# Decoder layer on one core: a fourth GpSimd pair of state-times-C products, shared C rows, joint norms, and u made one round ahead

## The chip, the cores and the metric

The kernel runs on one core of a Trainium2 chip. The metric is device time in microseconds of one launch. Besides the times there is a profile of one execution: what each engine did and when. The engines are named PE (TensorE, the matrix engine; PEld is its weight load), DVE (VectorE), ACT (ScalarE), POOL (GpSimd) and SP (SyncE, which here issues every DMA).

## What is computed

One decoder layer over x of shape (128, 64, 128): a selective state-space block, cross attention to a second sequence, a small feed-forward chain, each followed by a residual sum and a layer norm. The part that fills the time is the state-space block:

```python
dt = jax.nn.softplus(ts @ W_dt + b_dt)
A = -jnp.exp(A_log)
dA = jnp.exp(dt[..., None] * A)
dBu = dt[..., None] * Bmat[:, :, None, :] * h[..., None]
# step: state = Ai * state + dBui ; y = einsum('bhd,bd->bh', state, Ci)
y = _ssm(dA, dBu, C)
y = (y + h * D) * jax.nn.silu(gate)
x = _layernorm(x + y @ W_out)                        # first norm
x = _layernorm(x + _L0_xattn_ref(x, ctx, ctx, ...))  # 16 heads of 8, masked softmax; second norm
x = _layernorm(x + jnp.tanh(x @ W1 @ W2 @ W3 + b))   # third norm
```

There are 256 channels with 16 states each, for 8192 positions, all in float32. So the scan works on 16 times as many elements as the rest, and the products dBu and state times C are as large as the scan itself.

## The kernel before

**Tiling and rounds.** The batch is cut into 16 groups of 8 sequences (512 positions in a row of the free dimension). A round k works on group k in the state-space block (kind "S"), and beside it on the later stages of groups k-1, k-2 and k-3 (kinds T, U and V) and on the projections of group k+1 and k+2 (A and B). So round 2 to round 13 or so hold all kinds; the first and the last rounds hold fewer. `PIECES` lists at which of the 16 steps of a round each matmul piece stands.

**Steps.** A round has 16 steps n. A step covers four states of two channel blocks: 128 partitions times 1024 elements. Steps 0 to 7 belong to the first 128 channels ("half 0"), steps 8 to 15 to the others ("half 1"). A step is made of

- on ACT, two exponentials (`exp_da`, L701) into two PSUM banks, each of which waits until DVE's scan of the step before has read its bank;
- on POOL, one product `dbu_of` (L1208), u times B, 128x1024, into one of three buffers;
- on DVE, two scans (L1023), which read both;
- the state times C. For most steps DVE does it (`times_c`, L1030) with C spread by a PE matmul into a PSUM bank; for the pairs of steps in `POOL_PAIRS` = (0, 4, 6), that is steps 0, 1, 8, 9, 12 and 13, POOL does it (L1218) with C rows that a DMA has spread over the partitions (`c_rep`, two buffers used in turn);
- on PE, matmuls that sum the states of a pair into y.

**What sets the order.** Each engine has its own list, written out by hand, and goes through it in order; it waits on semaphores and never overtakes. On POOL the product of step n+1 stands at step n, so POOL is at most three products ahead of the scans. Between these stand the small operations: dt (`step_size`, L1223), u = dt times h (`step_input`, L1228), the residual sum of the feed-forward part (`add_ffn`, L1233) and `inverse_deviation`, four operations on 128x4 elements, for each of three norms (L1190 to L1198). The product of step 0 of the next round, which I call the first product of that round, is the last item on POOL's list for a round.

**Through DRAM and back.** u and dt are needed with each channel repeated over partitions. POOL makes u and dt (128x512 for each half), SP stores them to DRAM (`dt_rows`, `u_rows`), and reads them back spread over 128x4x512 (`spread_channels`: four DMAs of 256 KB each for `dt_rep` and for `u_rep`, for one half). B and C rows are spread in the same way (`spread_states`: four DMAs of 64 KB). For half 1 of a group this is done in its own round, for half 0 near the end of the round before. The first product of a half waits for all four `u_rep` DMAs of it, and the first exponential for `dt_rep`.

Of the kernel before, what the change touches and what calls it, by code (L numbers as in the profile page):

```python
# [6 lines left out]
def decoder_layer(nc, t, out_dram):  # L7
# [3 lines left out]
    B, S, D = t["x"].shape  # L11
# [33 lines left out]
    POOL_PAIRS = (0, 4, 6)  # L45
# [98 lines left out]
    with ctx:  # L144
# [13 lines left out]
        mhalf = sb("mhalf", [P, NP])  # L158
# [35 lines left out]
        c_rep = sb("c_rep", [P, 2, R])  # L194
# [92 lines left out]
        def _(sp):  # L287
# [46 lines left out]
            def load_c(i, group):  # L334

                use = group * len(POOL_PAIRS) + i
                wait(sp, cs_pool, (use - 1) * 2)
                spread_states(c_rep[:, use % 2, :], NS + N4 * (POOL_PAIRS[i] % NQ), group, c_loaded[use % 2])

# [5 lines left out]
            for k in range(-2, G + 3):  # L345
                kk = kinds(k)
                nxt = (k + 1) % 2
                if "S" in kk:

                    wait(sp, dbu_ready, k * STEPS)  # L350
                    for q in (2, 3):
                        spread_states(b_rep[:, q, :], N4 * q, k, b_loaded[q])
                if "A" in kk and k + 2 < G:
                    sp.wait_ge(bank_read[bank_of("xtr", k - 1)], read("xtr", k - 1))
                    sp.dma_start(x_in[:, :, :], x_rows[k + 2]).then_inc(x_loaded, 16)
                if "V" in kk:
# [11 lines left out]
                if "S" in kk:  # L368
                    if "T" in kk:
                        sp.wait_ge(bank_read[bank_of("outp", k)], read("outp", k))  # L370
                    sp.dma_start(x_res[:, :, :], x_rows[k]).then_inc(xres_loaded, 16)

                    sp.wait_ge(dt_ready, k * NH2 + 2)
                    sp.dma_start(dt_rows[k % 2, 1], dt[:, 1, :]).then_inc(dt_stored, 16)
                    sp.wait_ge(u_ready, k * NH2 + 2)
                    sp.dma_start(u_rows[k % 2, 1], u[:, 1, :]).then_inc(u_stored, 16)
                    wait(sp, exp_ready, k * STEPS * 2)
                    sp.wait_ge(dt_stored, (k + 1) * NH2 * 16)
                    spread_channels(dt_rep, dt_rows, k, 1, dt_loaded)
                    sp.wait_ge(u_stored, (k + 1) * NH2 * 16)  # L380
                    spread_channels(u_rep, u_rows, k, 1, u_loaded)
                    for i in range(1, len(POOL_PAIRS)):
                        load_c(i, k)
# [916 lines left out]
```

## Time and profile before

| | before |
|---|---|
| median of 3 runs | 1211.76 us (1211.44 to 1215.53) |
| the profiled execution, its own time | 1211.91 us |
| its span, first to last instruction | 1210.1 us |
| DVE busy | 1088.8 us (90%) |
| POOL busy | 997.8 us (82%) |
| PE busy | 943.0 us (78%) |
| ACT busy | 786.6 us (65%) |
| DMA, mean rate | 114 GB/s |

The profiled execution's own time is 1.8 us more than its span, and it lies within the runs. Busy time is the sum of an engine's instructions; on DVE and POOL each instruction begins a little before the one ahead of it has ended, so what an instruction costs in a row of them is the distance from start to start, not its length. A row of the timeline gives the start, the length (of all that it merges), the engine, the line, what is written and read, and in brackets the idle time ahead of it with what ended that.

### The profile page before, as it was taken

How to read it: one execution, taken by the hardware profiler on the slowest of the kernel's cores; microseconds unless marked ns; L12 is line 12 of the kernel's file. 1: busy time of each engine (PE TensorE's matmuls, PEld its weight loads, DVE VectorE, ACT ScalarE, POOL GpSimd, SP SyncE). 2: the span in 40 equal slices, each digit the busy share in tenths (PEclk: the TensorE clock that was granted, in tenths of full speed). 3: DMA queues.
4: the chain of work that ended last, by engine and by line, in shares of the span. 5: the costliest groups of instructions: out<-in, count | busy, mean ns of one | idle time of the engine just before them, and what ended most of it. 6: DMA issues, size and time to landing. Idle time of an engine off the chain costs nothing. (4 is left out here: it accounts for less than half of the span.)

```text
span 1210.1 us, 18891 instructions
## 1 busy us (share of the span) xinstructions
PE 943.0 (78%) x6380; PEld 455.3 (38%) x6380; DVE 1088.8 (90%) x1530; ACT 786.6 (65%) x1307; POOL 997.8 (82%) x636
## 2 busy tenths in 40 slices
PE   4466688787878888797879878887887878777783
PEld 2212234344433444343434434443443344333342
DVE  3487899999999999999999999999999999999962
ACT  2454666758576675857677676767767685765643
POOL 2589798997979799797989889797989979798912
PEclk9778799888888989888998979889998888988897
DMA  4646564453646545464655535465653535465000
GB/s 98 139 107 155 117 150 123 101 122 83 142 116 159 123 104 127 98 135 100 160 122 133 121 93 127 92 161 119 154 125 100 123 83 136 116 150 121 1 18 19
DMA packets 124882, 138.38 MB, mean 114 GB/s; under 512 B 34449, under 2 KB 68722, under 8 KB 124786
## 3 DMA queue, kind: packets, MB, share of 16 engines
q1 hardware_dynamic: 124786, 137.17, 48.2%
q8 instruction: 52, 0.85, 0.3%
q14 instruction: 44, 0.36, 0.1%
HBM read 110.89 MB, written 22.02 MB: 110 GB/s over the span
## 5 line engine op out<-in xcount | busy, mean ns | idle before, releaser
L1208 POOL TENSOR_TENSOR dbu<-u_rep,b_rep 128x1024 f32<-128x1024 f32 x256 | 600.0, 2361 | 37.7 <-DMA u_rep<-u_rows 32.0
L1023 DVE TENSOR_TENSOR_SCAN st<-ps,dbu 128x512 f32<-128x512 f32 x512 | 594.2, 1205 | 23.1 <-POOL dbu L1208 19.4
L701 ACT ACTIVATE ps<-dt_rep,a_rep 128x504 f32<-128x504 f32 x512 | 343.2, 682 | 183.9 <-DVE st L1023 180.0
L1218 POOL TENSOR_TENSOR st<-st,c_rep 128x1024 f32<-128x1024 f32 x96 | 226.7, 2361 | 33.1 <-DVE st L1023 33.1
L512 PE MATMUL ps<-st,ysel 128*32 128x512 f32 x1024 | 165.3, 724 | 93.4 <-DVE st L1030 72.1
L1030 DVE TENSOR_TENSOR st<-st,ps 128x1024 f32<-128x1024 f32 x160 | 194.5, 1215 | 4.4 <-PE ps L631 2.6
L534 PE MATMUL ps<-xTp,w_conv 128*128 128x512 f32 x256 | 139.9, 676 | 0.0
L715 ACT ACTIVATE pr<-pr 128x1024 f32<-128x1024 f32 x64 | 67.5, 1055 | 95.5 <-DVE pr L999 95.5
L482 PE MATMUL ps<-ident,pr 128*128 128x128 f32 x512 | 83.6, 317 | 49.3 <-ACT pr L715 49.3
L631 PE MATMUL ps<-ssp,selc 96*128 96x512 f32 x160 | 85.9, 619 | 34.1 <-DVE st L1030 34.1
L482 PEld LDWEIGHTS ps<-ident,pr 128*128 128x128 f32 x512 | 68.4, 164 | 96.4 <-issue 95.6
L495 PEld LDWEIGHTS ps<-v_bd,prT 128*64 128x64 f32 x2048 | 65.0, 138 | 52.4 <-issue 42.4
L992 DVE TENSOR_REDUCE nmax<-ps 128x16 f32<-128x1024 f32 x64 | 77.2, 1207 | 4.4 <-PE ps L474 4.1
L1190 POOL TENSOR_TENSOR rstd<-mv,eps 128x4 f32<-128x4 f32 x48 | 9.8, 204 | 85.6 <-DVE mv L976 85.6
L512 PEld LDWEIGHTS ps<-st,ysel 128*32 128x32 f32 x1024 | 21.5, 115 | 155.0 <-DVE st L1030 80.8
L999 DVE TENSOR_TENSOR pr<-ps,nmax 128x1024 f32<-128x1024 f32 x64 | 78.0, 1219 | 1.7
L474 PE MATMUL ps<-k_bd,qT 64*64 64x512 f32 x512 | 74.2, 653 | 0.0
L692 ACT ACTIVATE prT<-ps 128x512 f32<-128x512 f32 x128 | 69.0, 590 | 7.5 <-PE ps L482 6.8
L495 PE MATMUL ps<-v_bd,prT 128*64 128x18 f32 x2048 | 71.3, 212 | 2.7 <-ACT prT L692 2.7
L534 PEld LDWEIGHTS ps<-xTp,w_conv 128*128 128x128 f32 x256 | 53.7, 214 | 49.3 <-issue 47.9
L1223 POOL TENSOR_TENSOR dt<-dt,za 128x512 f32<-128x512 f32 x32 | 40.9, 1278 | 23.5 <-ACT za L742 23.5
L707 ACT ACTIVATE x<-r,rstd 128x128 f32<-128x128 f32 x128 | 52.3, 479 | 10.7 <-POOL rstd L1198 10.7
(126 smaller groups left out, 1292.9 us busy)
## 6 DMA issues: line engine op xcount, KB each, us to landing
dt_rep<-dt_rows SPq DMA_DIRECT2D x128, 256.0 KB, 4.7
u_rep<-u_rows SPq DMA_DIRECT2D x128, 256.0 KB, 7.8
b_rep<-bc_rows SPq DMA_DIRECT2D x256, 64.0 KB, 4.5
c_rep<-bc_rows SPq DMA_DIRECT2D x192, 64.0 KB, 7.3
dt_rows<-dt SPq DMA_DIRECT2D x32, 256.0 KB, 2.3
u_rows<-u SPq DMA_DIRECT2D x32, 256.0 KB, 2.0
x_in<-in_x_dram SPq DMA_DIRECT2D x16, 256.0 KB, 4.3
ctx_in<-in_ctx_dram SPq DMA_DIRECT2D x16, 256.0 KB, 3.1
```

The costliest lines, as they stand in the source:

```text
L482: last = nc.tensor.transpose(bank[:, c * P:(c + 1) * P], pr[:, j // 2 % 2, j % 2, c * P:(c + 1) * P], ident[:, :])
L495: last = mm(bank[b * S:(b + 1) * S, c * 2 * VW:(c + 1) * 2 * VW], src[:, (c % 4) * P + b * S:(c % 4) * P + (b + 1) * S], v_bd[:, 2 * i + b ...
L512: last = mm(ps[j * C32:(j + 1) * C32, Y_BANK, :], ysel[:, :], st[:, states(group, n), c * R:(c + 1) * R], start=False, stop=q == NQ - 1, s ...
L534: last = mm(ps[:, bank_of(name, k), :], w_conv[:, tap, c * P:(c + 1) * P], xTp[:, par if c == 0 else nxt, :, tap:tap + S], start=False, st ...
L631: mm(ps[:, C_BANK, :], selc[:, step_of(n)[1], :], ssp[0:SSP, par, :], start=True, stop=True).then_inc(c_ready, 1)
L701: A(batches(da[:, c, :])[:, :, 1:], batches(dt_rep[:, first + c, :])[:, :, 1:], ACT.Exp, scale=a_rep[:, first + c, q:q + 1]).then_inc(exp_ ...
L992: V.tensor_reduce(nmax[:, i % 2, :], src, AX.X, ALU.max, negate=True).then_inc(max_ready, 1)
L999: V.tensor_tensor(pr[:, i % 2, :, :].rearrange("p c (h s) -> p (c h) s", s=S), src, nmax[:, i % 2, :].unsqueeze(2).to_broadcast([P, H, S]) ...
L1023: V.tensor_tensor_scan(st[:, states(k, n), c * R:(c + 1) * R], da[:, c, :], dbu[:, (k * STEPS + n) % NDB, c * R:(c + 1) * R], 0.0, ALU.mul ...
L1030: V.tensor_tensor(both, both, ps[:, C_BANK, :].unsqueeze(1).to_broadcast([P, 2, R]), ALU.mult).then_inc(cs_ready, 1)
L1208: Q.tensor_tensor(dbu[:, (group * STEPS + n) % NDB, :].rearrange("p (c r) -> p c r", c=2), u_rep[:, first:first + 2, :], b_rep[:, q, :].un ...
L1218: Q.tensor_tensor(both, both, c_rep[:, use % 2, :].unsqueeze(1).to_broadcast([P, 2, R]), ALU.mult).then_inc(cs_pool, 1)
```

## The change

- `POOL_PAIRS` becomes (0, 2, 4, 6): steps 4 and 5 get their product with C on POOL, on DVE they lose it. On PE the matmul that spreads C for that pair goes.
- `c_rep` holds one place for each of the two sets of four states that POOL's pairs use (`C_PLACES`), and both halves use the same rows; a round loads 2 places (8 DMAs) where it loaded 3 (12 DMAs).
- The second norm of one group and the third norm of another are taken together on POOL at step 6 (128x8 elements), where they were two chains of four operations at steps 6 and 15. For this the statistics of the third norm move on DVE from step 13 to step 4 of the next round, and its scaling on ACT from step 0 to step 9; the last rounds take them apart as before.
- dt and u of half 1 are made in the round before, together with those of half 0: POOL's list has dt 0 at step 10, u 0 at step 11, dt 1 at step 12, add_ffn at step 13 and u 1 at step 14.
- SP's list follows: both dt rows are stored, one after the other, then u of half 0, then `dt_rep`, B rows 0 and `u_rep` of half 0; after that u of half 1, the next B rows, C rows and the ctx load. `dt_rep` and `u_rep` of half 1 are loaded in the round itself after the keys. The output store moves behind the store of the B and C rows.

The core of the diff:

```diff
-    POOL_PAIRS = (0, 4, 6)
+    POOL_PAIRS = (0, 2, 4, 6)
+
+    C_PLACES = sorted({pair % NQ for pair in POOL_PAIRS})
...
                 if "S" in kk:
+                    wait(sp, exp_ready, k * STEPS * 2)
+                    sp.wait_ge(dt_stored[1], (k + 1) * 16)
+                    spread_channels(dt_rep, dt_rows, k, 1, dt_loaded)
+                    sp.wait_ge(u_stored[1], (k + 1) * 16)
+                    spread_channels(u_rep, u_rows, k, 1, u_loaded)
...
+                if "A" in kk:
+
+                    for c in range(NH2):
+                        sp.wait_ge(dt_ready, (k + 1) * NH2 + 1 + c)
+                        sp.dma_start(dt_rows[nxt, c], dt[:, c, :]).then_inc(dt_stored[c], 16)
+                    sp.wait_ge(u_ready, (k + 1) * NH2 + 1)
+                    sp.dma_start(u_rows[nxt, 0], u[:, 0, :]).then_inc(u_stored[0], 16)
+                    wait(sp, exp_ready, (k * STEPS + HALF) * 2)
+                    sp.wait_ge(dt_stored[0], (k + 2) * 16)
+                    spread_channels(dt_rep, dt_rows, k + 1, 0, dt_loaded)
+                    wait(sp, dbu_ready, k * STEPS + HALF + 2)
                     sp.wait_ge(bc_stored, (k + 2) * 16)
+                    spread_states(b_rep[:, 0, :], 0, k + 1, b_loaded[0])
+                    sp.wait_ge(u_stored[0], (k + 2) * 16)
+                    spread_channels(u_rep, u_rows, k + 1, 0, u_loaded)
+                    sp.wait_ge(u_ready, (k + 1) * NH2 + 2)
+                    sp.dma_start(u_rows[nxt, 1], u[:, 1, :]).then_inc(u_stored[1], 16)
+                    wait(sp, dbu_ready, k * STEPS + HALF + 4)
+                    spread_states(b_rep[:, 1, :], N4, k + 1, b_loaded[1])
                     load_c(0, k + 1)
...
-                    if "S" in kk and n == 2:
-                        step_size(1, k)
-                    if "S" in kk and n == 3:
-                        step_input(1, k)
-                    if "A" in kk and n == 10:
-                        step_size(0, k + 1)
-                    if "A" in kk and n == 11:
-                        step_input(0, k + 1)
-                    if "U" in kk and n == 12:
+                        second_norm("V" in kk)
+                    if "A" in kk and n in (10, 12):
+                        step_size(n // 2 - 5, k + 1)
+                    if "A" in kk and n in (11, 14):
+                        step_input(n // 14, k + 1)
+                    if "U" in kk and n == 13:
                         add_ffn()
-                    if "U" in kk and n == 15:
-                        inverse_deviation(2, k - 2)
                     if "A" in kk and n == 15:
                         dbu_of(0, k + 1)
```

POOL's list from the product with C of step 9 to the first product of the next round, in the kernel before (`dbu` is the product with B, `st<-st,c_rep` the product with C):

```order
L1218 TENSOR_TENSOR st<-st,c_rep 128x1024
L1223 TENSOR_TENSOR dt<-dt,za 128x512
L1208 TENSOR_TENSOR dbu<-u_rep,b_rep 128x1024
L1228 TENSOR_TENSOR u<-dt,h 128x512
L1208 TENSOR_TENSOR dbu<-u_rep,b_rep 128x1024
L1233 TENSOR_TENSOR f<-x,f 128x512
L1208 TENSOR_TENSOR dbu<-u_rep,b_rep 128x1024
L1218 TENSOR_TENSOR st<-st,c_rep 128x1024
L1208 TENSOR_TENSOR dbu<-u_rep,b_rep 128x1024
L1218 TENSOR_TENSOR st<-st,c_rep 128x1024
L1190 TENSOR_TENSOR rstd<-mv,eps 128x4
```

and the same stretch of the changed kernel:

```order
L1251 TENSOR_TENSOR st<-st,c_rep 128x1024
L1256 TENSOR_TENSOR dt<-dt,za 128x512
L1241 TENSOR_TENSOR dbu<-u_rep,b_rep 128x1024
L1261 TENSOR_TENSOR u<-dt,h 128x512
L1241 TENSOR_TENSOR dbu<-u_rep,b_rep 128x1024
L1256 TENSOR_TENSOR dt<-dt,za 128x512
L1241 TENSOR_TENSOR dbu<-u_rep,b_rep 128x1024
L1251 TENSOR_TENSOR st<-st,c_rep 128x1024
L1266 TENSOR_TENSOR f<-x,f 128x512
L1241 TENSOR_TENSOR dbu<-u_rep,b_rep 128x1024
L1251 TENSOR_TENSOR st<-st,c_rep 128x1024
L1261 TENSOR_TENSOR u<-dt,h 128x512
```

A second dt and a second u have come in, and the chain of four small operations behind it has gone. SP's list over the same part of the round, before (one row may stand for several DMAs):

```order
L396 DMA dt_rows<-dt 128x512
L399 DMA u_rows<-u 128x512
L332 DMA dt_rep<-dt_rows 32x4x512 x4
L332 DMA u_rep<-u_rows 32x4x512 x4
L324 DMA b_rep<-bc_rows 32x512 x12
L355 DMA x_in<-in_x_dram 128x4x128
```

and in the changed kernel:

```order
L390 DMA dt_rows<-dt 128x512 x2
L392 DMA u_rows<-u 128x512
L335 DMA dt_rep<-dt_rows 32x4x512 x4
L327 DMA b_rep<-bc_rows 32x512 x4
L335 DMA u_rep<-u_rows 32x4x512 x4
L402 DMA u_rows<-u 128x512
L327 DMA b_rep<-bc_rows 32x512 x4
L327 DMA c_rep<-bc_rows 32x512 x4
L408 DMA ctx_in<-in_ctx_dram 128x4x128
```

The store of the second dt now stands ahead of the store of u and of both spreads, and four B DMAs stand between the spreads.

## Rows read from the trace of the kernel before

**Rows 1.** The page, parts 1 and 5: busy time; lines with length and idle time.

```profile
PE 943.0 (78%) x6380; PEld 455.3 (38%) x6380; DVE 1088.8 (90%) x1530; ACT 786.6 (65%) x1307; POOL 997.8 (82%) x636
L1208 POOL TENSOR_TENSOR dbu<-u_rep,b_rep 128x1024 f32<-128x1024 f32 x256 | 600.0, 2361 | 37.7 <-DMA u_rep<-u_rows 32.0
L1023 DVE TENSOR_TENSOR_SCAN st<-ps,dbu 128x512 f32<-128x512 f32 x512 | 594.2, 1205 | 23.1 <-POOL dbu L1208 19.4
```

**Rows 2.** Timeline of DVE: the first scans of rounds 0, 1, 8, 9, 15.

```profile
48.23 6.95 DVE L1023 TENSOR_TENSOR_SCAN st<-ps,dbu 128x512 f32<-128x512 f32 x6 [1.54 <-POOL dbu L1208]
...
112.27 2.34 DVE L1023 TENSOR_TENSOR_SCAN st<-ps,dbu 128x512 f32<-128x512 f32 x2 [3.09 <-POOL dbu L1208]
...
598.99 2.34 DVE L1023 TENSOR_TENSOR_SCAN st<-ps,dbu 128x512 f32<-128x512 f32 x2 [0.34 <-POOL dbu L1208]
...
667.86 2.34 DVE L1023 TENSOR_TENSOR_SCAN st<-ps,dbu 128x512 f32<-128x512 f32 x2 [0.69 <-POOL dbu L1208]
...
1085.56 2.34 DVE L1023 TENSOR_TENSOR_SCAN st<-ps,dbu 128x512 f32<-128x512 f32 x2 [0.98 <-POOL dbu L1208]
```

**Rows 3.** Timeline of DVE in round 8: steps 4, 5, 8 and 13.

```profile
620.13 1.22 DVE L1030 TENSOR_TENSOR st<-st,ps 128x1024 f32<-128x1024 f32 x1
621.26 2.33 DVE L1023 TENSOR_TENSOR_SCAN st<-ps,dbu 128x512 f32<-128x512 f32 x2
...
636.25 2.33 DVE L1023 TENSOR_TENSOR_SCAN st<-ps,dbu 128x512 f32<-128x512 f32 x2
...
655.54 0.85 DVE L972 BATCH_NORM_STATS2 stats<-f 128x6 f32<-128x128 f32 x4
...
656.72 1.19 DVE L992 TENSOR_REDUCE nmax<-ps 128x16 f32<-128x1024 f32 x1
```

**Rows 4.** Timeline of POOL, second part of round 8, to round 9's first product.

```profile
638.65 2.36 POOL L1218 TENSOR_TENSOR st<-st,c_rep 128x1024 f32<-128x1024 f32 x1 [2.14 <-DVE st L1023]
...
645.61 1.27 POOL L1223 TENSOR_TENSOR dt<-dt,za 128x512 f32<-128x512 f32 x1
646.85 2.36 POOL L1208 TENSOR_TENSOR dbu<-u_rep,b_rep 128x1024 f32<-128x1024 f32 x1
...
663.20 0.21 POOL L1190 TENSOR_TENSOR rstd<-mv,eps 128x4 f32<-128x4 f32 x1
...
665.35 6.99 POOL L1208 TENSOR_TENSOR dbu<-u_rep,b_rep 128x1024 f32<-128x1024 f32 x3 [0.29 <-DMA u_rep<-u_rows]
```

**Rows 5.** Timeline of SP's DMA queue in round 8 (start, time of issuing them).

```profile
599.61 11.64 SPq L342 DMA_DIRECT2D k_bd<-kT  x16
...
617.47 1.82 SPq L332 DMA_DIRECT2D dt_rep<-dt_rows  x4
...
649.87 0.42 SPq L396 DMA_DIRECT2D dt_rows<-dt  x1
...
652.27 1.76 SPq L332 DMA_DIRECT2D dt_rep<-dt_rows  x4
654.07 1.85 SPq L332 DMA_DIRECT2D u_rep<-u_rows  x4
```

**Rows 6.** Timelines of SP and POOL: other spreads and the products that waited.

```profile
33.78 1.78 SPq L332 DMA_DIRECT2D dt_rep<-dt_rows  x4
...
45.78 6.97 POOL L1208 TENSOR_TENSOR dbu<-u_rep,b_rep 128x1024 f32<-128x1024 f32 x3 [12.71 <-DMA u_rep<-u_rows]
...
629.52 4.67 POOL L1208 TENSOR_TENSOR dbu<-u_rep,b_rep 128x1024 f32<-128x1024 f32 x2 [0.36 <-DMA u_rep<-u_rows]
```

**Rows 7.** The tile u_rep, 590 to 670 us: issue to landing of one DMA.

```profile
DMA to landing us min/median/max: 6.5/8.0/9.8
```

**Rows 8.** DMA view, 652 to 666 us: the queue's packets, MB, share of engines; totals.

```profile
DMA packets 1733, 2.95 MB, mean 211 GB/s; under 512 B 300, under 2 KB 300, under 8 KB 1732
...
q1 hardware_dynamic: 1732, 2.93, 97.3%
```

**Rows 9.** Timeline of DVE in round 7, step 5: the gate waits.

```profile
554.77 0.69 DVE L980 SCALAR_TENSOR_TENSOR sg<-th,ps 128x512 f32<-128x512 f32 x1 [1.47 <-ACT th L769]
```

More of the change, by code:

```diff
@@ L234, in decoder_layer @@
         kbd_loaded = sem("kbd_loaded")
-        bc_stored, dt_stored, u_stored = sem("bc_stored"), sem("dt_stored"), sem("u_stored")
+        bc_stored, dt_stored, u_stored = (sem("bc_stored"), [sem(f"dt_half{i}_stored") for i in range(NH2)],
+                                           [sem(f"u_half{i}_stored") for i in range(NH2)])
         b_loaded = [sem(f"b{q}_loaded") for q in range(NQ)]
-        c_loaded = [sem(f"c{i}_loaded") for i in range(2)]
+        c_loaded = [sem(f"c{i}_loaded") for i in C_PLACES]
         dt_loaded = [sem(f"dt_half{i}_loaded") for i in range(NH2)]
@@ L332, in spread_channels, with load_c @@
                     sp.dma_start(dst[i * C32:(i + 1) * C32, half * N4:(half + 1) * N4, :], src).then_inc(loaded[half], 16)
[L334 to L338, printed above, removed]
+            def load_c(place, group):
+                q = C_PLACES[place]
+                last = max(pair for pair in POOL_PAIRS if pair % NQ == q)
+                if group > 0:
+                    sp.wait_ge(cs_pool, (group - 1) * POOL_STEPS + products(2 * last + 2, True))
+                spread_states(c_rep[:, place, :], NS + N4 * q, group, c_loaded[place])
             def load_keys(first):
@@ L371, in _ @@
                     sp.dma_start(x_res[:, :, :], x_rows[k]).then_inc(xres_loaded, 16)
[L373 to L383, printed above, removed]
                 if "A" in kk:
@@ L704, in normalise @@
                 def normalise(w, group, src, dst, done):
-                    act.wait_ge(rstd_ready[w], group + 1)
+                    if w < 2:
+                        act.wait_ge(rstd_ready[w], group + 1)
+                    elif group < G - 3:
+                        act.wait_ge(rstd_ready[1], group + 2)
+                    else:
+                        act.wait_ge(rstd_ready[2], group - (G - 3) + 1)
                     for i in range(NP):
-                        last = A(dst[:, i, :], src[:, i, :], ACT.Identity, bias=rstd[:, w, 3, i:i + 1],
-                                 scale=rstd[:, w, 1, i:i + 1])
+                        last = A(dst[:, i, :], src[:, i, :], ACT.Identity, bias=rstd[:, 3, w, i:i + 1],
+                                 scale=rstd[:, 1, w, i:i + 1])
                     last.then_inc(done, 1)
@@ L754, in pieces_a @@
                         wait(act, u_ready, (k + 1) * NH2)
-                        wait(act, dt_stored, (k + 1) * NH2 * 16)
+                        for c in range(NH2):
+                            wait(act, dt_stored[c], (k + 1) * 16)
                         softplus_in(0)
@@ L865, in iteration @@
                         exp_da(m)
-                    if "V" in kk and m == 0:
+                    if "V" in kk and m == 9:
                         third_norm(k - 3)
@@ L1145, in iteration @@
                         scan(n)
+                    if "V" in kk:
+                        first_v(n)
                     if "U" in kk:
```

102 lines of the change are left out of this document (53 added, 49 removed).

## The prediction, made before the changed kernel ran

> **What bounds the kernel now.** I read the page first, then the timelines of DVE, POOL and SP over one full round, then what POOL's longest waits end on. The page has two engines near the top, DVE at 90% and POOL at 82% [rows 1], and says who waits for whom between them: POOL's products with B wait for the DMA of u_rep (32.0 of 37.7 us), and the scans wait for POOL's products (19.4 of 23.1 us). An average does not say which of the two sets the length of a round, so I followed round 8. It runs from the first scan at 598.99 to the first scan of round 9 at 667.86, 68.9 us [rows 2]. Its scans of step 8 end at 636.25 + 2.33 = 638.58 [rows 3]. POOL's product with C of step 8 had waited 2.14 us for just that and starts at 638.65 [rows 4]. From there POOL has no gap up to 663.20, does one norm, and waits 0.29 us for u_rep before the first product of round 9 at 665.35; the scan follows 2.51 us later, having waited 0.69 us for it. So a round is a chain of three links: **DVE's first half (39.7 us to the start of that product with C), POOL's second half (26.7 us, its end tied with a DMA landing), and the first product (2.5 us)**. The reader is to see that the fullest engine, DVE, is not the bound in the second half, and that the spread of u lands with no slack. Rounds 1 to 14 take (1085.56 - 112.27) / 14 = 69.5 us each [rows 2]. The excess over round 8 is largely a wait of 1.47 us for a gate's tanh that some rounds have at step 5 [rows 9].
>
> **First link: DVE, steps 0 to 8.** Two products with C leave. One costs 621.26 - 620.13 = 1.13 us from start to start, so -2.26. The statistics of the third norm come into this half; they cost 656.72 - 655.54 = 1.18 us [rows 3]. Together -1.08: 39.66 becomes 38.58. POOL's two added products there cost it 2.32 each (three operations from 638.65 to 645.61 [rows 4]), but dt and u of half 1 leave this half (2 x 1.24, 646.85 - 645.61), and 2.14 us of waiting stand before the product with C of step 8. I cost them at nothing. At step 5 the gate is asked for at the same time as before (-1.13 + 1.18), and PE has one spreading matmul less ahead of it, so I drop the 1.47 us wait. If it stays in a third of the rounds, it costs 7 us.
>
> **Second link: POOL and SP.** POOL's own list from that product with C to the first product was 663.20 - 638.65 = 24.55 us plus the norm. The norm goes, a dt and a u come in: 24.55 + 2 x 1.24 = 27.0 us. By POOL alone the round would be 38.58 + 27.0 + 2.51 = 68.1 us, 1.4 us less than now.
>
> But the load of u_rep starts later. SP stores both dt rows before u of half 0, so everything behind stands until the dt of half 1 is done. Call that moment T. From the product with C of step 8, POOL has three big operations (6.96), dt 0 (1.24), one (2.32), u 0 (1.24), one (2.32) and dt 1 (1.24): T = 15.3 us after it. Then SP issues two stores, four dt_rep, four B and four u_rep at 0.46 us each (four took 1.82 [rows 5]): dt_rep starts at T + 0.9, u_rep at T + 4.6, its last DMA at T + 6.0. How long until u_rep has landed is read where a product waited for it. From the first dt_rep issue to the product it took 45.78 - 33.78 = 12.0 us and 629.52 - 617.47 = 12.05 us [rows 5, 6], and 665.35 - 652.27 = 13.1 us in round 8 [rows 4, 5]. The queue is full in that time: 97.3% of 16 engines' time at 211 GB/s [rows 8]. So the four B DMAs that now stand between the spreads (4 x 64 KB = 262 kB) add 262 / 211 = 1.2 us. I take 12.05 + 1.2 after T + 0.9, that is **T + 14.2**. POOL gets to the first product at 27.0 - 15.3 = T + 11.7. So it **waits 2.5 us in every round**. The bounds: not before the last u_rep DMA plus the shortest issue-to-landing time, T + 6.0 + 6.5 = T + 12.5 (wait 0.8) [rows 7]; not after 13.1 + 1.2 + 0.9 = T + 15.2 (wait 3.5). The middle is nearest to two of three measured spreads. That wait is not hidden: DVE's second half ends before POOL's, and the first scan can't begin without the product.
>
> The Trainium skill, page "DMA: Bandwidth & Descriptors", section "Specifications", puts the limit of HBM for one core at about 358 GB/s. By that rate the spread would take some 5 us less, an estimate, and no wait would be left. The full queue at 211 GB/s in these rows speaks against it; by the page the sum would be that of the first rival below.
>
> **Half 1's spread** moves behind the keys, without a wait of its own. From u 1 (done at T + 11.7) SP has 23 issues (u, B 1, C, ctx, B 2 and 3, C, x_in), 10.6 us, then the keys, 11.64 us [rows 5]: dt_rep starts at T + 34.0. The new round's first scan is at T + 14.2 + 2.5 = T + 16.7, so that is 17.3 us into the round; before it was 617.47 - 598.99 = 18.5. u_rep lands 12.05 later, 29.4 us into the round, where the product took it at 30.5 [rows 2, 6]. That is tight but no later, and the 2.14 us before the product with C cover it. The B 1 rows are issued by T + 14.1; POOL asks for them two products after T + 14.2. The third norm's scaling at ACT's step 9 delays exponentials by some 1.6 us in a half in which DVE idles: nothing.
>
> **The sum.** New round: 38.58 + 15.3 + 14.2 + 2.51 = 70.6 us against 69.5, +1.1; 14 rounds, **+15.1**. Before round 0 the spread starts one dt later (1.24) and has B inside (1.2): **+2.7** with the issue. Round 0 (112.27 - 48.23 = 64.0 [rows 2]): 15 products, 34.8, less 2.5 up to the product with C, then 15.3 + 14.2 + 2.5 = 64.3, **+0.3**. Round 15 has no next spread; DVE sets it and loses two products with C, **-2.3**. Behind it the third norm's statistics now stand ahead of the row maximum, between 0 and 1.18, and DVE waits there a little: **+0.4**. Sum +16.2: span 1226.3, own time 1228.1 with the 1.8 us around the span. The profiled execution (1211.91) stands at the median, so I predict **1228 us**, 1.3% slower.
>
> **Rivals.**
>
> *The spread lands in time.* If the loads ran faster than now, POOL's list would be the second link: 68.1 us a round, -1.4 x 14 = -20, round 0 about -3, the last -2: 1188 us. For it speaks that POOL loses a norm and DVE two products, against it that the same spread already ended POOL's waits in three places with 12 to 13 us. Chance 0.14. It is also what the page's rate would give.
>
> *The spread lands at its early bound, or DVE's first half gives more back than two products* (its waits for PE at the round's start vanish, since PE catches up while the first scan waits). With the wait at 0.8 to 1.7 us a round is 68.9 to 69.8: 1202 to 1216 us. Chance 0.16.
>
> *Both spreads late.* The first at its late bound (+1.0 a round, 1242 us), and then half 1 as well: it decides once SP gets past the keys over 2 us later than I count, since then the product of step 8 delays the product with C. Each further us costs 14: up to 1257. For it: SP issues 23 DMAs between u 1 and the keys. Against: B and C DMAs behind the spread wait for nothing. Chance 0.12.
>
> *The change does not free DVE at all*, because scans wait for POOL at steps 4 to 7: then the first link stays 39.7, 1243 us. It is in the late case.
>
> **Chances and range.** Forecast, 1216 to 1242: 0.58. Range 1202 to 1246, which leaves out the first rival and the far end of the late one. A measurement of this kernel can tell about 0.5% (6 us) from no change. Faster by more than that (under 1206): the first rival and a little of the second, 0.19. Within: the rest of the second and a little of the forecast's low end, 0.13. Slower: 0.68.
>
> **What would show it.** In the new profile: POOL's first product of each round waits about 2.5 us for u_rep; the scan of step 0 waits for it, some 4 us in all, which makes DVE's idle time behind POOL about 60 us where it was 19.4; first dt_rep issue about 16 us after the product with C of step 8; spread to landing about 13.3 us; first scan to end of the scans of step 8 about 38.5 us; product of step 8 without a wait, or a wait under 1 us; round length 70.6 us. Wrong would be: no u_rep wait at the round's border (first rival), a spread shorter than 12 us, or POOL waiting at step 8 for u_rep by more than 2 us (late rival).

## The result, and the profile after

The change makes the kernel slower: 1243.14 us (median of 4 runs, 1241.97 to 1243.85) against 1212.68 us (4 runs beside it), a ratio of 1.0247 with a 95% interval of 1.0226 to 1.0268. The forecast was 1228 us and its range 1202 to 1246. So the sign and the range held, and the forecast value is 15 us too low: the measured loss is 30.5 us where about 16 were forecast, and the result lies just above the band of 1216 to 1242 us in which I had put the forecast itself.

The page of the changed kernel: its head, the busy times, and the two lines that answer to [rows 1] (busy us, mean ns of one | idle us before them and what ended most of it).

```profile
span 1241.7 us, 18723 instructions
PE 935.9 (75%) x6348; PEld 457.0 (37%) x6348; DVE 1053.0 (85%) x1498; ACT 788.8 (64%) x1307; POOL 1059.7 (85%) x616
L1036 DVE TENSOR_TENSOR_SCAN st<-ps,dbu 128x512 f32<-128x512 f32 x512 | 594.3, 1205 | 82.9 <-POOL dbu L1241 56.6
L1241 POOL TENSOR_TENSOR dbu<-u_rep,b_rep 128x1024 f32<-128x1024 f32 x256 | 600.1, 2360 | 62.7 <-DMA u_rep<-u_rows 62.3
```

Each of the two fullest engines has 15% idle. DVE has 35.8 us less work than before and the span is 31.6 us longer: no engine's work is the bound. What grew is waiting. POOL's products wait 62.3 us for u_rep where they waited 32.0, and the scans wait 56.6 us for POOL where they waited 19.4 [rows 1].

The timeline of DVE (start, length, engine, line, what is written and read; in brackets the idle time ahead and what ended it): the first scans of rounds 1, 8, 9 and 15, which answer to [rows 2].

```profile
115.93 2.34 DVE L1036 TENSOR_TENSOR_SCAN st<-ps,dbu 128x512 f32<-128x512 f32 x2 [5.11 <-POOL dbu L1241]
...
614.21 2.34 DVE L1036 TENSOR_TENSOR_SCAN st<-ps,dbu 128x512 f32<-128x512 f32 x2 [1.46 <-POOL dbu L1241]
...
686.09 2.34 DVE L1036 TENSOR_TENSOR_SCAN st<-ps,dbu 128x512 f32<-128x512 f32 x2 [3.13 <-POOL dbu L1241]
...
1116.64 2.34 DVE L1036 TENSOR_TENSOR_SCAN st<-ps,dbu 128x512 f32<-128x512 f32 x2 [4.53 <-POOL dbu L1241]
```

Rounds 1 to 14 take (1116.64 - 115.93) / 14 = 71.48 us each where they took 69.52; 70.6 was forecast. A wait of this kind, of 1.46 to 5.11 us, stands at every border of two rounds.

POOL in round 8, from the product with C of step 8 to the first product of round 9; this answers to [rows 4].

```profile
653.41 2.37 POOL L1251 TENSOR_TENSOR st<-st,c_rep 128x1024 f32<-128x1024 f32 x1 [1.45 <-DVE st L1036]
...
667.49 1.26 POOL L1256 TENSOR_TENSOR dt<-dt,za 128x512 f32<-128x512 f32 x1
...
679.20 1.28 POOL L1261 TENSOR_TENSOR u<-dt,h 128x512 f32<-128x512 f32 x1
...
683.62 6.95 POOL L1241 TENSOR_TENSOR dbu<-u_rep,b_rep 128x1024 f32<-128x1024 f32 x3 [3.13 <-DMA u_rep<-u_rows]
```

SP's DMA queue over the same time (start, time of issuing them); this answers to [rows 5].

```profile
620.43 11.64 SPq L347 DMA_DIRECT2D k_bd<-kT  x16
632.18 1.81 SPq L335 DMA_DIRECT2D dt_rep<-dt_rows  x4
...
661.67 7.43 SPq L390 DMA_DIRECT2D dt_rows<-dt  x2
669.14 0.43 SPq L392 DMA_DIRECT2D u_rows<-u  x1
669.67 1.86 SPq L335 DMA_DIRECT2D dt_rep<-dt_rows  x4
671.63 2.64 SPq L327 DMA_DIRECT2D b_rep<-bc_rows  x4
674.32 1.92 SPq L335 DMA_DIRECT2D u_rep<-u_rows  x4
```

The reader is to see the wait in both lists. The two stores of dt span 7.43 us on SP, because the second stands in the queue until POOL has made dt of half 1 at 668.75. Only then come the store of u, which POOL had finished about 4 us earlier (it began it at 663.93), and the three groups of loads. POOL has all its own work done at 680.49 and stands still for 3.13 us, until u_rep is there.

The queue is full in this stretch, as it was before, at 228 GB/s where it was 211 [rows 8]. The DMA view from 669 to 684 us (packets, MB, mean rate; then the queue's share of 16 engines):

```profile
DMA packets 1941, 3.41 MB, mean 228 GB/s; under 512 B 288, under 2 KB 288, under 8 KB 1938
...
q1 hardware_dynamic: 1938, 3.38, 98.8%
```

The Trainium skill, page "DMA: Bandwidth & Descriptors", section "Specifications", puts the limit of HBM for one core at about 358 GB/s; these spreads keep the engines 98.8% busy at 228 GB/s, so that limit is not what sets their time here.

### The profile page after: what moved, and what is told of

Read it like the earlier page. It is cut to its first block and busy times, and to the rows that moved or that the text cites. A ratio compares the mean times of both kernels' runs of the same rounds, so it can differ in the third digit from the quotient of the medians.

```text
span 1241.7 us, 18723 instructions
## 1 busy us (share of the span) xinstructions
PE 935.9 (75%) x6348; PEld 457.0 (37%) x6348; DVE 1053.0 (85%) x1498; ACT 788.8 (64%) x1307; POOL 1059.7 (85%) x616
## 5 line engine op out<-in xcount | busy, mean ns | idle before, releaser
L1036 DVE TENSOR_TENSOR_SCAN st<-ps,dbu 128x512 f32<-128x512 f32 x512 | 594.3, 1205 | 82.9 <-POOL dbu L1241 56.6
L1241 POOL TENSOR_TENSOR dbu<-u_rep,b_rep 128x1024 f32<-128x1024 f32 x256 | 600.1, 2360 | 62.7 <-DMA u_rep<-u_rows 62.3
L1251 POOL TENSOR_TENSOR st<-st,c_rep 128x1024 f32<-128x1024 f32 x128 | 302.1, 2360 | 36.2 <-DVE st L1036 36.2
L518 PE MATMUL ps<-st,ysel 128*32 128x512 f32 x1024 | 168.3, 735 | 122.3 <-DVE st L1043 91.7
L1043 DVE TENSOR_TENSOR st<-st,ps 128x1024 f32<-128x1024 f32 x128 | 155.6, 1215 | 2.2 <-PE ps L637 0.2
L540 PE MATMUL ps<-xTp,w_conv 128*128 128x512 f32 x256 | 146.9, 705 | 0.0
L488 PE MATMUL ps<-ident,pr 128*128 128x128 f32 x512 | 88.1, 329 | 40.6 <-ACT pr L727 40.6
L488 PEld LDWEIGHTS ps<-ident,pr 128*128 128x128 f32 x512 | 71.3, 169 | 90.8 <-issue 89.7
L540 PEld LDWEIGHTS ps<-xTp,w_conv 128*128 128x128 f32 x256 | 56.8, 226 | 52.4 <-issue 50.6
L538 PE MATMUL ps<-ones_b,brows 96*128 96x512 bf16 x32 | 15.9, 496 | 66.9 <-DVE att L1023 57.0
L637 PE MATMUL ps<-ssp,selc 96*128 96x512 f32 x128 | 65.7, 594 | 0.0
L1256 POOL TENSOR_TENSOR dt<-dt,za 128x512 f32<-128x512 f32 x32 | 40.9, 1277 | 24.4 <-ACT za L754 24.4
L475 PE MATMUL ps<-maskneg,identb 128*128 128x512 bf16 x128 | 40.6, 400 | 25.9 <-ACT qT L698 13.1
```

Source lines behind the costliest of these rows:

```text
L488: last = nc.tensor.transpose(bank[:, c * P:(c + 1) * P], pr[:, j // 2 % 2, j % 2, c * P:(c + 1) * P], ident[:, :])
L518: last = mm(ps[j * C32:(j + 1) * C32, Y_BANK, :], ysel[:, :], st[:, states(group, n), c * R:(c + 1) * R], start=False, stop=q == NQ - 1, s ...
L540: last = mm(ps[:, bank_of(name, k), :], w_conv[:, tap, c * P:(c + 1) * P], xTp[:, par if c == 0 else nxt, :, tap:tap + S], start=False, st ...
L1036: V.tensor_tensor_scan(st[:, states(k, n), c * R:(c + 1) * R], da[:, c, :], dbu[:, (k * STEPS + n) % NDB, c * R:(c + 1) * R], 0.0, ALU.mul ...
L1043: V.tensor_tensor(both, both, ps[:, C_BANK, :].unsqueeze(1).to_broadcast([P, 2, R]), ALU.mult).then_inc(cs_ready, 1)
L1241: Q.tensor_tensor(dbu[:, (group * STEPS + n) % NDB, :].rearrange("p (c r) -> p c r", c=2), u_rep[:, first:first + 2, :], b_rep[:, q, :].un ...
```

## The experiments

Each kernel is the changed kernel with one thing altered, or an earlier experiment with one thing more. The table has the median, the ratio to the kernel before, which ran again beside each of them (medians 1210.02 to 1212.68 us; the ratio is to those runs), and the mean of rounds 1 to 14 in the three links of the prediction, read from the starts of the rows in each profiled execution: first scan to the start of the product with C of step 8; from there to the start of the first product of the next round; from there to the next first scan. Since the kernel before differs by up to 2.7 us between these sessions, two kernels from different sessions are not told apart below some 3 us.

| kernel | us | ratio (95% interval) | link 1 | link 2 | link 3 | round |
|---|---|---|---|---|---|---|
| before | 1212.68 | | 40.20 | 26.59 | 2.73 | 69.52 |
| changed | 1243.14 | 1.0247 (1.0226 to 1.0268) | 39.02 | 29.97 | 2.48 | 71.48 |
| e1: u of half 0 stored first | 1213.58 | 1.0029 (1.0008 to 1.0051) | 39.64 | 26.90 | 3.31 | 69.85 |
| e2: B rows behind the spread | 1248.17 | 1.0306 (1.0268 to 1.0343) | 39.20 | 29.93 | 2.50 | 71.62 |
| e3: three pairs | 1277.28 | 1.0548 (1.0505 to 1.0590) | 41.21 | 29.69 | 2.49 | 73.39 |
| e4: third norm at ACT's step 10 | 1240.14 | 1.0243 (1.0205 to 1.0281) | 39.04 | 29.92 | 2.48 | 71.43 |
| e5: e1, half 1's spread ahead of the keys | 1202.09 | 0.9926 (0.9899 to 0.9953) | 38.46 | 26.93 | 3.25 | 68.65 |
| e6: e5 and third norm at step 10 | 1187.90 | 0.9821 (0.9795 to 0.9848) | 38.58 | 26.94 | 2.50 | 68.02 |
| e7: e6 and first product ahead of u 1 | 1176.30 | 0.9721 (0.9690 to 0.9752) | 39.04 | 25.69 | 2.64 | 67.37 |
| e8: u of half 1 made in its own round | 1205.27 | 0.9968 (0.9940 to 0.9996) | 38.62 | 25.09 | 5.45 | 69.17 |
| e9: e8 and third norm at step 10 | 1175.67 | 0.9713 (0.9675 to 0.9750) | 38.68 | 24.85 | 3.49 | 67.02 |
| e10: e7 with three pairs | 1210.96 | 1.0007 (0.9988 to 1.0027) | 41.07 | 25.69 | 2.72 | 69.48 |
| e11: e7, dt of half 1 stored first | 1229.20 | 1.0146 (1.0099 to 1.0194) | 38.99 | 29.06 | 2.48 | 70.53 |

**e1: the store order alone.** The theory said that the place of one store on SP's list makes the loss.

```diff
-                    for c in range(NH2):
-                        sp.wait_ge(dt_ready, (k + 1) * NH2 + 1 + c)
-                        sp.dma_start(dt_rows[nxt, c], dt[:, c, :]).then_inc(dt_stored[c], 16)
+                    sp.wait_ge(dt_ready, (k + 1) * NH2 + 1)
+                    sp.dma_start(dt_rows[nxt, 0], dt[:, 0, :]).then_inc(dt_stored[0], 16)
...
                     spread_channels(u_rep, u_rows, k + 1, 0, u_loaded)
+                    sp.wait_ge(dt_ready, (k + 1) * NH2 + 2)
+                    sp.dma_start(dt_rows[nxt, 1], dt[:, 1, :]).then_inc(dt_stored[1], 16)
```

> The changed kernel, with SP storing u of half 0 right after dt of half 0; dt of half 1 is stored only after the u_rep issue. Nothing else moves. Queue theory (the spread of u stands behind dt of half 1): the first dt_rep issue comes about 3.5 us earlier, 12.2 us after the product with C of step 8 where it was 16.3, u_rep is there when POOL asks for it, POOL's second link falls from 30.0 to 27.0 us, and the round from 71.5 to about 68.2: about 1195 us. Rival (the three-engine chain itself got longer by the fourth pair and the moved norm, the wait for u_rep only takes the place of another): POOL or DVE waits elsewhere and the time stays above 1235 us.

Link 2 fell from 29.97 to 26.90 us, POOL's own list, as the theory said. But the time is 1213.58 us, not the 1195 us expected. POOL's timeline of round 8 and SP's show where the rest went.

```profile
629.92 2.35 POOL L1242 TENSOR_TENSOR dbu<-u_rep,b_rep 128x1024 f32<-128x1024 f32 x1 [2.74 <-DMA u_rep<-u_rows]
```

```profile
605.84 11.65 SPq L347 DMA_DIRECT2D k_bd<-kT  x16
617.59 1.81 SPq L335 DMA_DIRECT2D dt_rep<-dt_rows  x4
```

The wait for u_rep has moved from the border to the product of step 8. The spread of half 1 still stands behind sixteen key DMAs, which take 11.65 us of issuing. Link 1 is 0.6 us longer for it. And DVE, which now has no wait at the border to absorb it, stops for 1.75 us at step 10 in its own second half:

```profile
640.11 2.34 DVE L1037 TENSOR_TENSOR_SCAN st<-ps,dbu 128x512 f32<-128x512 f32 x2 [1.75 <-issue]
```

This scan needs an exponential, and ACT's list has the scaling of the third norm in front of it (step 9). The changed kernel has the same stall; there it is absorbed. Three waits lay on top of each other, and the outer one hid the others; e5 and e6 below take away the other two.

**e2: the B rows.** The prediction had 1.2 us for four B DMAs between the spreads.

```diff
                     spread_channels(dt_rep, dt_rows, k + 1, 0, dt_loaded)
+                    sp.wait_ge(u_stored[0], (k + 2) * 16)
+                    spread_channels(u_rep, u_rows, k + 1, 0, u_loaded)
                     wait(sp, dbu_ready, k * STEPS + HALF + 2)
                     sp.wait_ge(bc_stored, (k + 2) * 16)
                     spread_states(b_rep[:, 0, :], 0, k + 1, b_loaded[0])
-                    sp.wait_ge(u_stored[0], (k + 2) * 16)
-                    spread_channels(u_rep, u_rows, k + 1, 0, u_loaded)
```

> The changed kernel, with the four B DMAs of the next round's first rows issued behind the u_rep DMAs instead of between dt_rep and u_rep; dt of half 1 stays ahead. Queue theory: 256 KB fewer stand ahead of u_rep, the wait for u_rep falls by 1.2 us a round (3.1 to about 1.9), but the product then waits for the B rows, which land a little behind it, so the gain is 0 to 1.2 us a round: 1226 to 1243 us, 1235 likely. Rival (issue time on SP is what counts, 1.85 us for four DMAs): the same gain, up to 1.9 us a round, 1215 us.

No gain: link 2 is 29.93 us, and the time, 1248.17 us, lies 5 us above the changed kernel's and outside the 1226 to 1243 us that were expected. The page's line of the products shows that the wait stayed and only partly changed its name: 25.6 of its 63.9 us end with u_rep now.

```profile
L1241 POOL TENSOR_TENSOR dbu<-u_rep,b_rep 128x1024 f32<-128x1024 f32 x256 | 600.3, 2362 | 63.9 <-DMA u_rep<-u_rows 25.6
```

The first product reads u_rep and b_rep both, and the same bytes go through a full queue. So the order of the two is worth nothing. Whether the B rows are worth 1.2 us if they leave that window altogether, this run doesn't say, and why the time rose by 5 us stays open.

**e3: the fourth pair.**

```diff
-    POOL_PAIRS = (0, 2, 4, 6)
+    POOL_PAIRS = (0, 4, 6)
```

> The changed kernel with POOL_PAIRS = (0, 4, 6), so the products with C of steps 4 and 5 are back on DVE; all else as changed. Chain theory: the first link is DVE's and grows by 2.26 us, the second is set by the spread and keeps its 30.0 us: round 73.7, 1243 + 15 x 2.2 = 1276 us. Rival (the fourth pair overloads POOL and is what costs time): POOL's 4.6 us a round come back and the time falls below 1230 us.

1277.28 us, 34 us slower than the changed kernel, within 2 us of what was expected. Link 1 grows by 2.2 us, two products with C at 1.13 us, and link 2 stays. So the fourth pair does free DVE, and the rest of the change costs 1277.28 - 1212.68 = 65 us.

**e4: the scaling on ACT.**

```diff
-                    if "V" in kk and m == 9:
+                    if "V" in kk and m == 10:
                         third_norm(k - 3)
```

> The changed kernel with ACT's scaling of the third norm at step 10 instead of 9. In the trace of the changed kernel DVE waits 1.75 us at the scan of step 10 in each round, for exponentials that stand behind this scaling. Queue theory: that wait lies in a half in which DVE has time left, so it hides: 1243 us, within 4 us. Rival (the moved scaling is a main cause): 1.75 x 14 = 24 us come back, 1219 us.

The median is 3 us lower, which hardly counts: the ratio to the kernel before is 1.0243 where it was 1.0247, and the rounds are as long as before (71.43 and 71.48). The waits show the cover at work. Between 200 and 1000 us DVE's "issue" waits before the scans fall from 17.7 to 2.0 us, and its waits for POOL's product rise from 31.1 to 45.6 us: what one wait gave back the other took.

**e5 and e6: the two inner waits.** e5 puts the loads of `dt_rep` and `u_rep` of half 1 ahead of the keys; e6 adds the edit of e4.

```diff
+                if "S" in kk:
+                    wait(sp, exp_ready, k * STEPS * 2)
+                    sp.wait_ge(dt_stored[1], (k + 1) * 16)
+                    spread_channels(dt_rep, dt_rows, k, 1, dt_loaded)
+                    sp.wait_ge(u_stored[1], (k + 1) * 16)
+                    spread_channels(u_rep, u_rows, k, 1, u_loaded)
                 if "T" in kk:
...
                         load_keys(first)
                 if "S" in kk:
-                    wait(sp, exp_ready, k * STEPS * 2)
-                    sp.wait_ge(dt_stored[1], (k + 1) * 16)
-                    spread_channels(dt_rep, dt_rows, k, 1, dt_loaded)
-                    sp.wait_ge(u_stored[1], (k + 1) * 16)
-                    spread_channels(u_rep, u_rows, k, 1, u_loaded)
```

> The kernel of e1 (u of half 0 stored first), and dt_rep and u_rep of half 1 issued ahead of the 16 key DMAs instead of behind them. In e1 POOL waited 30 us between 200 and 1000 us for u_rep, 2.5 to 2.7 us at the product of step 8, and started the product with C of step 8 up to 2.1 us late. Queue theory: that wait goes (the spread starts 11.6 us earlier), the round is 38.7 + 0.1 + 27.0 + 2.5 = 68.3 us where DVE's second half allows it: 1195 us, 1202 if DVE's wait for exponentials at step 10 now shows. Rival (half 1's wait is covered by the wait for the scan): no change from e1, 1213 us.

> The kernel of e5 with ACT's scaling of the third norm at step 10 instead of 9. In e4 this gave 3 us, with the spread's wait as cover. Queue theory: without that cover DVE's 1.75 us at step 10 counts in rounds where DVE's second half is the later one, so this is worth 3 to 14 us against e5: about 1192 us. Rival (it never was on the path): within 3 us of e5.

e5 takes 11.5 us off e1, and link 1 falls to 38.46. What is left on its page is the stall in front of the scans, "issue" here, in the first of these two lines.

```profile
L1038 DVE TENSOR_TENSOR_SCAN st<-ps,dbu 128x512 f32<-128x512 f32 x512 | 594.6, 1205 | 38.8 <-issue 22.6
L1243 POOL TENSOR_TENSOR dbu<-u_rep,b_rep 128x1024 f32<-128x1024 f32 x256 | 601.5, 2367 | 14.3 <-DMA u_rep<-u_rows 10.9
```

In e6 POOL's product ends most of that idle time again, and the edit that gave 3 us in e4 gives 14.2 us here (1202.09 to 1187.90).

**e7: POOL's last operation.** With no wait left at the border, POOL's own list is link 2, and u of half 1 is the one item on it that nobody needs before the first product.

```diff
-                    if "A" in kk and n in (11, 14):
-                        step_input(n // 14, k + 1)
+                    if "A" in kk and n == 11:
+                        step_input(0, k + 1)
...
                         dbu_of(0, k + 1)
+                        step_input(1, k + 1)
```

On SP the first B rows go ahead of the stores of dt, and the store of u of half 1 goes behind the C rows.

> The kernel of e6; POOL does the first product of the next round ahead of u of half 1 instead of behind it, and SP loads the B rows of that product ahead of the dt store, and the next B and C rows ahead of the store of u of half 1. POOL's second link loses 1.24 us (27.0 to 25.8), the spread loses the 256 KB between its halves. Chain theory: round 67.0 to 67.5, about 1180 us. Rival (DVE's own second half, 28 us, is the bound by now): as e6.

1176.30 us: link 2 falls by 1.25 us, one operation of 1.24. The round falls by only 0.65 us, since link 1 is 0.46 us longer than in e6 and link 3 0.15; in link 1 DVE now waits at more places for ACT and PE (between 200 and 1000 us it waits 4.7 us for a tanh before `h` and 2.1 us for PE before `rden`). The starts of the first scans of rounds 8 and 9, with the wait that is left:

```profile
580.41 2.34 DVE L1038 TENSOR_TENSOR_SCAN st<-ps,dbu 128x512 f32<-128x512 f32 x2 [0.47 <-POOL dbu L1243]
...
647.41 2.34 DVE L1038 TENSOR_TENSOR_SCAN st<-ps,dbu 128x512 f32<-128x512 f32 x2
```

**e8 and e9: does u have to be made a round ahead?** e8 is the changed kernel with dt and u of half 1 made, stored and spread in their own round again, on POOL at steps 2 and 3 as before, and with the first B rows ahead of the stores of dt. e9 adds the edit of e4.

```diff
-                    if "A" in kk and n in (10, 12):
-                        step_size(n // 2 - 5, k + 1)
-                    if "A" in kk and n in (11, 14):
-                        step_input(n // 14, k + 1)
+                    if "S" in kk and n == 2:
+                        step_size(1, k)
+                    if "S" in kk and n == 3:
+                        step_input(1, k)
+                    if "A" in kk and n == 10:
+                        step_size(0, k + 1)
+                    if "A" in kk and n == 11:
+                        step_input(0, k + 1)
```

> The changed kernel with one part undone: dt and u of half 1 are made in their own round again, at POOL's steps 2 and 3, and SP stores and spreads them there, as in the kernel before; the B rows of the first product load ahead of the dt store, as before. The fourth pair, the shared C rows and the joint norms stay. Queue theory: the wait for u_rep goes (dt of half 1 is no longer ahead of it), POOL's second link is 24.6 us of work, tied with the spread at 26.3: round 38.9 + 26.3 + 2.5 = 67.8, about 1190 us, so that the u-ahead part costs all of the loss. Rival (the fourth pair or the norms cost it): above 1215 us.

> The kernel of e8 (dt and u of half 1 made in their own round again) with ACT's scaling of the third norm at step 10 instead of 9. In e8 the first scan of a round came 4.4 to 6.9 us after POOL began its product, where 2.5 is the product: DVE's own second half was the later link, with a wait of 1.75 us for exponentials at step 10. Theory (that wait is on the path once u_rep is not): 1.7 us a round come back, 1205 - 20 = 1185 us, and making u a round ahead has then no value of its own. Rival (DVE's second half is late for another reason): 1200 us or more.

e8 missed its 1190 us, but it is 38 us faster than the changed kernel, more than the whole loss. Link 2 falls to 25.09, while link 3 grows to 5.45, because DVE itself is late for the first scan. Its page and its timeline give a reason: the stall at step 10, 24.4 us in all.

```profile
L1037 DVE TENSOR_TENSOR_SCAN st<-ps,dbu 128x512 f32<-128x512 f32 x512 | 594.5, 1205 | 40.4 <-issue 24.4
...
633.20 2.34 DVE L1037 TENSOR_TENSOR_SCAN st<-ps,dbu 128x512 f32<-128x512 f32 x2 [1.75 <-issue]
```

With the scaling moved, e9 is 29.6 us faster (1175.67 us) where 20 were expected, and level with e7. The stall is only a part of that. Between 200 and 1000 us DVE's "issue" waits fall from 20.2 to 5.9 us, and its waits for PE before the row maximum (`nmax`), in the same half, from 19.3 to 5.4 us; why the second go too, no run shows. The line of the scans in e9:

```profile
L1037 DVE TENSOR_TENSOR_SCAN st<-ps,dbu 128x512 f32<-128x512 f32 x512 | 594.6, 1205 | 24.7 <-POOL dbu L1242 14.6
```

Making u a round ahead, freed of its side effects (e7), is thus worth no more than not doing it (e9). e7 and e9 are 2.8% and 2.9% faster than the kernel before.

**e10 and e11: each suspect put back into e7.** e10 has the edit of e3. e11 moves one statement:

```diff
                     sp.dma_start(dt_rows[nxt, 0], dt[:, 0, :]).then_inc(dt_stored[0], 16)
+                    sp.wait_ge(dt_ready, (k + 1) * NH2 + 2)
+                    sp.dma_start(dt_rows[nxt, 1], dt[:, 1, :]).then_inc(dt_stored[1], 16)
                     sp.wait_ge(u_ready, (k + 1) * NH2 + 1)
...
                     spread_channels(u_rep, u_rows, k + 1, 0, u_loaded)
-                    sp.wait_ge(dt_ready, (k + 1) * NH2 + 2)
-                    sp.dma_start(dt_rows[nxt, 1], dt[:, 1, :]).then_inc(dt_stored[1], 16)
```

> The kernel of e7 (the fastest so far, 1176 us) with POOL_PAIRS = (0, 4, 6): the products with C of steps 4 and 5 back on DVE. Chain theory: the first link is DVE's and grows by 2.26 us a round, less what the pair of dt and u gives on POOL (nothing, it waits there anyway): 1176 + 15 x 2.2 = 1209 us, so that the fourth pair is what the rest of the change pays for. Rival (POOL is the bound in e7 and the pair only moves work between two full engines): within 10 us of 1176.

> The kernel of e7 with one thing put back from the changed kernel: SP stores dt of half 1 ahead of u of half 0. Queue theory: the spread then starts 15.3 + 0.9 us after the product with C of step 8 and takes 12.05 us, so POOL's first product starts at 28.3 us where it is 25.8 now: 2.5 us a round, 1176 + 37 = 1213 us; and since PE idles at the border again, the granted clock at the start of a round falls below that of e7 (1.00) and the first link gets some tenths longer. Rival (the order only mattered together with the rest of the changed kernel's list): below 1190 us.

e10 is 35 us slower than e7: the fourth pair is worth the same with and without the waits. e11 is 53 us slower than e7, where 37 were expected. POOL's timeline of e11 shows round 8's product with C of step 8 and, with the wait back, round 9's first product:

```profile
648.27 2.36 POOL L1253 TENSOR_TENSOR st<-st,c_rep 128x1024 f32<-128x1024 f32 x1 [0.92 <-DVE st L1038]
...
677.40 2.36 POOL L1243 TENSOR_TENSOR dbu<-u_rep,b_rep 128x1024 f32<-128x1024 f32 x1 [3.32 <-DMA u_rep<-u_rows]
```

Link 2 takes 3.37 us more, link 3 0.16 less and link 1 the same, so that rounds 1 to 14 take 3.16 us more each, 44 us in all. The rest is at the start: round 0 begins at 51.8 us where it began at 47.9, since the same list runs ahead of round 0, and it takes 4.5 us longer. This shows the cause: one DMA of 256 KB, issued ahead of nine others on an in-order list and waiting there for its data, costs 53 us. One thing that I expected did not come: link 1 is 38.99 us where it is 39.04 in e7, and not some tenths longer.

## Why the prediction was right in its cause and short in its size

**The bound and the cause: right.** The chain of three links was the right reading. T, the end of dt of half 1, was put 15.3 us after the product with C of step 8; it is 668.75 - 653.41 = 15.34. The first dt_rep issue was put at T + 0.9; it is 669.67, T + 0.92. POOL was to be ready at T + 11.7; it is 680.49, T + 11.74. e11 against e7 shows the cause alone, e1 shows that the border's wait goes with it.

**The spread: short by 0.7 us.** I took u_rep to land at T + 14.2; in round 8 the first product starts at 683.62, T + 14.87, and in the mean of the rounds link 2 is 29.97 where 29.5 was forecast. The term that was too small is "12.05 + 1.2 after T + 0.9", 13.25: it took 683.62 - 669.67 = 13.95. Part of it is in the issue: the four b_rep took 2.64 us in SP's row where I had 1.85 from four others. I had chosen two undisturbed spreads over the 13.1 us of round 8, which lay at just this place of the program; the row nearest in place would have been nearer. The upper bound of the wait, 3.5 us, held for the 3.13 of round 8. 0.47 x 14 = 6.6 us of the miss.

**Link 1: short by 0.44 us.** Forecast 38.58, measured 39.02 in the mean. Two products less and the statistics more is what DVE's list shows, and e3 confirms the price of the products. What I had put at nothing is that a wait for PE grows. Round 8, the residual sum at step 1, before and after (both timelines of DVE):

```profile
607.45 0.69 DVE L1043 TENSOR_TENSOR r<-ps,x_res 128x512 f32<-128x512 f32 x1 [0.54 <-PE ps L577]
```

```profile
623.29 0.69 DVE L1056 TENSOR_TENSOR r<-ps,x_res 128x512 f32<-128x512 f32 x1 [1.16 <-PE ps L583]
```

0.62 us more, and 653.41 - 614.21 = 39.20 is 38.58 + 0.62. So round 8's miss in this link has the size of this wait. The section at the end shows what stands beside it in the rows. I had even listed the reverse as a rival ("its waits for PE at the round's start vanish, since PE catches up while the first scan waits"). PE doesn't catch up: it waits too, and its matmuls come back slower. 0.44 x 14 = 6.2 us of the miss.

**Start and end: short by 3 us.** Round 0 starts at 51.7 us where 48.2 + 2.7 = 50.9 was forecast. Round 15 and the tail were put at -1.9 us and came out at (1241.7 - 1116.64) - (1210.1 - 1085.56) = +0.5. The scans of round 15 end 65.3 us after its first, only 0.7 earlier than before and not 2.3. Round 15 has no wait for a next spread that would cover the others: DVE waits 0.56 us for PE at step 1, where it did not wait before, and 1.24 us at the scan of step 10, behind ACT's third norm:

```profile
1158.62 2.34 DVE L1036 TENSOR_TENSOR_SCAN st<-ps,dbu 128x512 f32<-128x512 f32 x2 [1.24 <-issue]
```

The whole miss is 6.6 + 6.2 + 0.8 + 2.4 = 16.0 us against 1241.7 - 1226.3 = 15.4 (the forecast's terms are rounded).

**Steps that held.** The statement about the gate's wait at step 5: the row of the gate in round 8 has no wait, and the line's whole idle time fell from 9.5 to 2.7 us.

```profile
639.40 0.66 DVE L993 SCALAR_TENSOR_TENSOR sg<-th,ps 128x512 f32<-128x512 f32 x1
```

Half 1's spread was called "tight but no later": its first issue came at 632.18, 18.0 us into the round (forecast 17.3, before 18.5), and the product of step 8 doesn't wait. It was right for this kernel and only for it. Only in rounds 1 and 2 does that product wait for more than half a microsecond (2.45 and 1.29 us). As soon as rounds shorten at the border (e1), this spread is what ends last.

**"Nothing" was a price under cover.** I costed the third norm on ACT at nothing, naming the half in which DVE idles as its cover. Under that cover it costs 3 us at most (e4), without it 14 us (e6 against e5), or 30 us together with a wait for PE that went with it (e9 against e8).

**The rivals.** *The spread lands in time* fell: the wait is there at the borders. *The change does not free DVE* had 1243 us, just the measured number, but by luck: link 1 fell from 40.20 to 39.02 us, and e3 puts 2.2 us on it. *The early bound* fell with 3.13 us at the border against 0.8 to 1.7. *Both spreads late* had 1242 us for its first part, the late bound, and in number the result lies there; its second part, a wait at step 8, happened in rounds 1 and 2 alone. So its number came from another mix: half the way to the late bound and a longer link 1.

**The sign in one sum.** The fourth pair gives 34 us (e3) and the rest of the change takes 65; 65 - 34 = 31, the measured loss (1243.14 - 1212.68 = 30.5).

## What to carry to other kernels

On a list of DMAs that is issued in order, the place of a store that waits for its data can cost far more than the 0.4 us that it takes to issue: before moving one, name every transfer behind it and who waits for the last. When one wait per round is removed, list what else is late by less than it, since such a price is zero only under its cover. Here three more edits brought 37 us once the first was made (e1 to e7); of these only the move of the third norm was also run under the cover, where it was worth 3 us at most. Where a transfer's duration decides, take it from the instance at the same place in the program.

## What the runs showed of the hardware that I had not expected

**A short stop of one engine comes back as a wait for PE, at a lower granted clock.** The windows of 8 us from the first scan of a round (us, busy us and count of PE, PEld, DVE, ACT, POOL; granted clock; DMA share; GB/s), for the kernel before, the changed one, e7, and e11 in rounds 8 and 9:

```profile
599.00:607.00 8.00, 5.46 (x23) 3.60 (x20) 7.87 (x9) 3.26 (x6) 8.00 (x4) 0.79 0.31 75
```

```profile
614.00:622.00 8.00, 4.92 (x12) 2.77 (x13) 7.75 (x9) 3.11 (x4) 8.00 (x5) 0.57 0.66 168
```

```profile
580.40:588.40 8.00, 7.24 (x74) 4.97 (x71) 7.96 (x10) 3.15 (x5) 8.00 (x4) 1.00 0.50 149
```

```profile
609.60:617.60 8.00, 5.11 (x19) 3.02 (x20) 7.88 (x9) 3.14 (x5) 8.00 (x4) 0.79 0.49 148
679.80:687.80 8.00, 5.04 (x11) 2.89 (x12) 7.88 (x9) 3.11 (x4) 8.00 (x4) 0.58 0.53 148
```

DVE waits at the border, so PE, which waits for an attention result of DVE, idles. The granted clock of the next 8 us is 0.57, near the lower of its two levels (1.2 GHz of 2.4), where the kernel before had 0.79 and e7 1.00. PE's timelines show the idle time and what the four convolution matmuls then take: before, changed, e7.

```profile
601.86 0.39 PE L532 MATMUL ps<-ones_b,brows 96*128 96x512 bf16 x1 [2.54 <-DVE att L1010]
602.08 2.67 PE L534 MATMUL ps<-xTp,w_conv 128*128 128x512 f32 x4
```

```profile
617.08 0.61 PE L538 MATMUL ps<-ones_b,brows 96*128 96x512 bf16 x1 [3.66 <-DVE att L1023]
617.48 3.62 PE L540 MATMUL ps<-xTp,w_conv 128*128 128x512 f32 x4
```

```profile
583.28 0.39 PE L540 MATMUL ps<-ones_b,brows 96*128 96x512 bf16 x1 [0.61 <-DVE att L1025]
583.50 1.88 PE L542 MATMUL ps<-xTp,w_conv 128*128 128x512 f32 x4
```

With 0.61 us of idle time the four take 1.88 us, with 3.66 us of it 3.62 us. Behind them stands the output projection whose result DVE asks for at step 1: its wait is 1.16 us in the changed kernel, and in e11, in round 9, 1.37 us.

```profile
689.17 0.69 DVE L1058 TENSOR_TENSOR r<-ps,x_res 128x512 f32<-128x512 f32 x1 [1.37 <-PE ps L585]
```

The Trainium skill, page "TensorE: Matmul & The Clock Gate", section "Part 1: The HAM clock gate", has the array at 1.2 GHz when it has been idle and at 2.4 GHz when busy; the rows agree in direction. In e11's rounds 2 to 13 the wait at step 1 is 1.10 to 1.79 us in the eight rounds whose first 8 us have a clock of 0.57 to 0.63, and 0.32 to 0.58 us in the four with 0.79. That the clock lengthens this wait was read from such rows, and no run changed it alone: PE also starts later there, as its idle time shows. Nor does the wait always lengthen link 1. In e11 it is 1.1 us longer than in e7, but link 1 is not, since the waits of DVE for ACT that e7 has in this link are nearly gone.

**The joint norm is not free on POOL.** The power on 128x8 elements takes 1.64 us where it takes 1.02 on 128x4, in the timeline of the changed kernel's round 8:

```profile
625.86 1.02 POOL L1210 TENSOR_TENSOR rstd<-rstd,mhalf 128x4 f32<-128x4 f32 x1
...
642.80 1.64 POOL L1210 TENSOR_TENSOR rstd<-rstd,mhalf 128x8 f32<-128x8 f32 x1
```

So two norms in one chain save only 0.4 us of the second power and the three short operations of 0.2 us each, and they do so in a half where POOL waited anyway [rows 4]; what link 2 gained is that no chain stands in it any more.
